# One metaformer block on one core: tokens ordered by pooled pixel, native fp32 QKV, token-major second norm, gates spread by transfers

### What is the reference?

```python
# x: (1, 96, 48, 48)
n = (x - mean_c) / sqrt(var_c + 1e-6)                       # over the 96 channels
qkv = einsum('bchw,oc->bohw', n, w_qkv) + b_qkv             # 288 channels
qkv = qkv.reshape(b, 288, 24, 2, 24, 2).max(axis=(3, 5))    # 2x2 max pooling
qkv = depthwise_conv3x3(qkv, w_dw) + b_dw                   # 9 taps a channel
q, k, v = split(qkv, 3)                                     # 8 heads x 12 channels x 576
q, k = q / norm(q), k / norm(k)                             # over the 576 pixels
attn = einsum('bhcn,bhdn->bhcd', q, k) * temperature        # 12 x 12 a head
out = sum(topk_softmax(attn, kk) @ v * a for kk, a in zip((6, 8, 9, 9), (a1, a2, a3, a4)))
out = gelu(out)
out = repeat(out, 2, 2)                                     # back to 48x48
x = x + einsum('bchw,oc->bohw', out, w_proj) + b_proj

t = tokens(x)                                               # 2304 x 96
n = layernorm(t, eps=1e-5)
probs = softmax(n @ gate_w + gate_b)                        # 4 experts
masked = probs * (one of the 2 largest);  masked /= masked.sum() + 1e-9
h = gelu(n @ w1[e] + b1[e])                                 # 96 -> 384, each expert
y = h @ w2[e] + b2[e]                                       # 384 -> 96
t = t + sum over e of masked[:, e] * y[e]
```

### What was edited?

- The host orders the tokens by pooled pixel: four neighbours of one pooling window lie side by side, in x, in its transposed copy and in the output.
- The QKV products and the key's convolution are native fp32 products, one for each three of before. All value taps are done by VectorE, which pools the values from a copy in SBUF.
- The attention's GELU writes each pixel four times; the projection is done a second time with the tokens on the partitions, and added to the transposed copy of x: the second norm reads that sum. The first three tiles are normalised by themselves, the other 15 together.
- The gate scores come from the same products (four more columns beside the projection's 96, and x times the centred gate weights), scaled by the norm's factor; their softmax is made of a tanh.
- The gates are transposed, written to a scratch tensor in HBM, and read back broadcast over 96 partitions. VectorE adds the projection into xs (channel-major); GpSimd adds all experts' outputs.
- In the first chunk the second product is native fp32, without a split. In the others ScalarE does the GELU twice, into the high part and into the whole one; VectorE makes the low part. The hardware loops are unrolled.

The diff, cut to its core:

```diff
+QKV_ORDER = ((K, 0), (Q, 0), (K, 1), (Q, 1), (V, 0), (V, 1), (K, 2), (Q, 2), (K, 3), (Q, 3), (K, 4), (Q, 4),
+             (K, 5), (Q, 5), (V, 2), (V, 3), (V, 4), (V, 5))
+WHOLE = (0, 1, 2, 3, 4, 5)
+KEPT = 4
...
         @block.sync
+            sp.wait_ge(gate_copied, 1)
+            sp.dma_start(scratch, gate_t[:, :]).then_inc(gate_out, 16)
+            sp.wait_ge(gate_out, 16)
+            for c in range(NCH):
+                rows = scratch[c * TPC * E:(c + 1) * TPC * E, :].rearrange("a b -> (a b)")
+                sp.dma_start(spread_gates(c),
+                             rows.unsqueeze(0).broadcast_to([C, E * CH])).then_inc(gb_in[c], 16)
...
         @block.gpsimd
-            for t in range(1, 9):
-                pool.wait_ge(vprod_done, t + 1)
-                if t >= 2:
-                    pool.wait_ge(v_ready, t - 1)
-                pool.tensor_tensor(vc[:, :], vc[:, :], v_buffer(t), ALU.add).then_inc(v_ready, 1)
+            for k in range(8, NT, 3):
+                normalise(k)
...
+            for i in range(E):
+                s = slice(i * HID, (i + 1) * HID)
+                pool.tensor_tensor(w1_lo[:, s], w1s[:, s], w1_hi[:, s].bitcast(F32), ALU.subtract).then_inc(w_lo, 1)
...
+            for i in range(E):
+                s = slice(i * HT * C, (i + 1) * HT * C)
+                pool.tensor_tensor(w2_lo[:, s], w2s[:, s], w2_hi[:, s].bitcast(F32), ALU.subtract).then_inc(w_lo, 1)
...
         @block.scalar
+            for c in range(NCH):
+                act.wait_ge(av_done, 1 + c // 3)
+                act.activation(pixels(cols(go, c)[0:C]), bank(c // 3, cols=C, at=c % 3 * C).unsqueeze(2).broadcast_to(
+                    [C, C, 4]), ACT.Gelu).then_inc(go_done, 1)
...
+                if n not in WHOLE:
+                    act.activation(cols(h_hi, n % HB, 2 * CH).rearrange("p (j n) -> p j n", n=CH), src, ACT.Gelu)
+                act.activation(cols(hf, n % HB, 2 * CH).rearrange("p (j n) -> p j n", n=CH), src,
+                               ACT.Gelu).then_inc(gelu_done, 1)
...
         @block.vector
+            dve.wait_ge(pool_done, 12)
+            for t in range(9):
+                taps(Q, qkc, t, q_tap)
+            dve.wait_ge(q_tap, 18)
+            q = qkc[:, 0:PIX]
+            ssq_q = mark(dve.scalar_tensor_tensor(sqj[:, :], q, 1.0, q, ALU.mult, ALU.mult, accum_out=ssq[:, 0:1]))
+            for h in range(2):
+                dve.wait_ge(v_copied, 3 * (h + 1))
+                dve.tensor_reduce(padded(V)[:, 1 + 12 * h:13 + 12 * h, 1:1 + POOL],
+                                  vraw[0:C, h * 3 * CH:(h + 1) * 3 * CH].rearrange("p (a b y) -> p a b y", a=12, y=4),
+                                  AX.X, ALU.max).then_inc(vpool_done, 1)
+            dve.wait_ge(vpool_done, 2)
+            for t in range(9):
+                taps(V, vc, t, v_tap)
...
+            def add_x(c):
+                dve.wait_ge(x2p_done, c + 1)
+                dve.tensor_tensor(cols(x2t, c, TPC * XW), bank(6 + c % 2, 128, TPC * XW), cols(xte, c, TPC * XW),
+                                  ALU.add).then_inc(x2t_added, 1)
...
+            def add_residual(c):
+                p = pr[:, c * C:(c + 1) * C].unsqueeze(2).broadcast_to([C, C, 4])
+                dve.tensor_tensor(pixels(cols(xs, c)), pixels(cols(xs, c)), p, ALU.add).then_inc(acc[c], 1)
+
+            def split(n):
+                if n in WHOLE:
+                    return
+                dve.wait_ge(gelu_done, n + 1)
+                s = slice(n % HB * 2 * CH, (n % HB + 1) * 2 * CH)
+                dve.tensor_tensor(h_lo[:, s], hf[:, s], h_hi[:, s].bitcast(F32), ALU.subtract).then_inc(h_split, 1)
...
         @block.tensor
+                pe.matmul(bank(QKV_BANKS[n % 6], cols=CH), pars[0:C1, P_QKV + g * C:P_QKV + (g + 1) * C], cols(xn, c),
+                          start=True, stop=True).then_inc(qkv_done, 1)
-                three(bank(QKV_BANKS[n % 6], cols=CH), par_hi[:, w], par_lo[:, w], cols(xn_hi, c),
-                      cols(xn_lo, c)).then_inc(qkv_done, 1)
...
+            def project(c):
+                pe.wait_ge(go_done, c + 1)
+                if c >= 2:
+                    pe.wait_ge(x2t_added, c - 1)
                 for t in range(TPC):
                     k = c * TPC + t
+                    ins = pe.matmul(bank(6 + c % 2, 128, XW, at=t * XW), go[:, k * 128:(k + 1) * 128], pars[:, P_PROJ:P_PROJ + XW], start=True,
+                                    stop=True)
+                ins.then_inc(x2p_done, 1)
...
-                pe.matmul(bank(6 + e % 2, cols=CH), sel_b[:, e * C:(e + 1) * C], cols(gateT, c),
-                          start=True, stop=True).then_inc(gb_done, 1)
...
+                    if n in WHOLE:
+                        ins = pe.matmul(o, w2s[:, w], hf[:, s], start=(t == 0), stop=(t == HT - 1))
+                    else:
+                        ins = three(o, w2_hi[:, w], w2_lo[:, w], h_hi[:, s], h_lo[:, s], start=(t == 0),
+                                    stop=(t == HT - 1))
```

More of the change, by code:

```diff
@@ L14 @@
 C = 96
+C1 = C + 1
 IMG = 48
@@ L30 @@
 NT = TOK // 128
-HALF = NCH // 2
 NPAIR = NH // 2
 LAG = 2
[L35 to L53, removed]
 HB = 3
 BANK = 512
+HP = PIX // 2
 TB = PIX // C
-HP = PIX // 2
+XW = C + E
 P_QKV = 0
 P_PROJ = P_QKV + 3 * C
-P_GATE = P_PROJ + C
+P_PG = P_PROJ + C
+P_PN = P_PG + E
+P_GATE = P_PN + C1
 P_DW = P_GATE + E
[L64 to L67, removed]
+P_BDW = P_DW + 27
+P_TEMP = P_BDW + 3
 P_A = P_TEMP + 1
@@ L74, with before, owner, owner2 @@
 K_BLK = K_ID + 128
-K_TRI = K_BLK + C
-K_END = K_TRI + DH * DH
-QKV_ORDER = [(g, c) for half in range(2) for g in (2, 1, 0) for c in range(half * HALF, (half + 1) * HALF)]
+K_THR = K_BLK + C
+K_CEN = K_THR + DH * DH
+K_GTHR = K_CEN + C
+K_BG = K_GTHR + E * E
+K_END = K_BG + E
+LN1_FIRST = 6
+XT_PIECES = (0, 3, 6, 12, 18)
+Q, K, V = 0, 1, 2
+QKV_ORDER = ((K, 0), (Q, 0), (K, 1), (Q, 1), (V, 0), (V, 1), (K, 2), (Q, 2), (K, 3), (Q, 3), (K, 4), (Q, 4),
+             (K, 5), (Q, 5), (V, 2), (V, 3), (V, 4), (V, 5))
+QKV_BANKS = (0, 1, 2, 3, 6, 7)
+TURN_BEFORE = {0: (0, 1), 6: (2,), 7: (3,), 9: (4,), 11: (5,)}
+WHOLE = (0, 1, 2, 3, 4, 5)
+KEPT = 4
+R_MAGIC = 1596536000.0
+R_C0 = 1.6056
+R_K = 0.375 ** 0.5
+IDLE_START = 18
+def before(n, group):
+    return sum((g == V) == (group == V) for g, _ in QKV_ORDER[:n])
+def owner(k):
+    return k % 3
+def owner2(k):
+    return (0, 1, 0)[k] if k < 3 else k % 3
+def owned(k, who, of):
+    return sum(of(i) == who for i in range(k + 1))
+def splits(n):
+    return sum(i not in WHOLE for i in range(n + 1))
 def finished(q):
     return tuple(e for e in range(E) if (HT * e + HT - 1) // 2 == q)
[L88 to L128, removed]
+def build(nc, x, xt, par, b1, w1, w2, const, scratch, out):
     ctx = ExitStack()
@@ L219, in build @@
+        gb = sb("gb", [C, (NCH - 2) * E * CH])
+        hf = sb("hf", [128, HB * 2 * CH])
         h_hi = sb("h_hi", [128, HB * 2 * CH], F32R)
         h_lo = sb("h_lo", [128, HB * 2 * CH], F32R)
+        go = vraw
         y0 = sb("y0", [C, KEPT * CH])
         yg = sb("yg", [C, E * CH])
[L225 to L228, removed]
@@ L256, in build @@
[L256 to L262, removed]
+        xt_in = [sem(f"xt_in{i}") for i in range(len(XT_PIECES) - 1)]
@@ new lines, in build @@
+        normed2 = [sem(f"normed2_{n}") for n in ("dve", "act", "pool")]
+        turned2, xn2_hi, xn2_lo = sem("turned2"), sem("xn2_hi"), sem("xn2_lo")
+        gs_done, tanh_done, gate_done, gate_turned, gate_copied, gate_out = (
+            sem(n) for n in ("gs_done", "tanh_done", "gate_done", "gate_turned", "gate_copied", "gate_out"))
+        gb_in = [sem(f"gb_in{c}") for c in range(NCH)]
+        l1_done, gelu_done, h_split, l2_done = (sem(n) for n in ("l1_done", "gelu_done", "h_split", "l2_done"))
@@ L263, in build @@
+        y0_done, kept_gated, y_gated = sem("y0_done"), sem("kept_gated"), sem("y_gated")
+        acc = [sem(f"acc{c}") for c in range(NCH)]
         out_done = sem("out_done")
@@ L389, in _ @@
-            pool.wait_ge(w_split, 3)
-            low(w2_lo[:, :], w2s[:, :], w2_hi[:, :], w_split)
-            pool.wait_ge(w_split, 4)
-            pool.wait_ge(gate_split, 1)
-            low(gate_r[:, E:2 * E], pars[:, P_GATE:P_GATE + E], gate_r[:, 0:E], gate_split)
-            pool.wait_ge(gate_split, 2)
-            pool.wait_ge(x_in, 16)
-            pool.wait_ge(proj_ready, 1)
-            for y in range(2):
-                xv, pv = x2_views(pr[:, :], HALF, NCH, y)
-                pool.tensor_tensor(xv, xv, pv, ALU.add).then_inc(x2_ready[1], 1)
@@ new lines, in _, with add_expert @@
+            pool.memset(xn_hi[C:C1, :].bitcast(F32), 1.0).then_inc(hl_rows, 1)
+            pool.memset(xn_lo[C:C1, :].bitcast(F32), 0.0).then_inc(hl_rows, 1)
+            pool.wait_ge(hl_rows, 2)
+            pool.wait_ge(ln2_rstd, 2)
+            for k in range(5, NT, 3):
+                normalise2(k)
+            def add_expert(c, e):
+                g = c * E + e
+                if g < KEPT:
```

(199 more changed lines are left out.)

1115 lines of the change are left out of this document (483 added, 632 removed).

### Where does the old version spend its time?

How to read it: one execution, slowest core, us unless ns; L and a number is a source line. 1 busy time by engine, 2 the same in 40 slices (tenths; PEclk the granted TensorE clock), 3 DMA queues, 4 the chain that set the end, 5 groups by cost and what they waited for, 6 DMA issues and landing times.

```text
span 181.7 us, 2582 instructions
## 1 busy us (share of the span) xinstructions
PE 144.6 (80%) x778; PEld 118.9 (65%) x781; DVE 142.8 (79%) x338; ACT 92.2 (51%) x161; POOL 77.3 (43%) x73
## 2 busy tenths in 40 slices
PE   7949999900059593977999959859999999999971
PEld 2416799900055252565998748659999999999960
DVE  0799799999996369999617937985678988889892
ACT  2456969330013110467429858713667667667640
POOL 8654847999700035043400343662252252242332
PEclk9996999995556759999999999956999999999998
DMA  5992000000000000000000000010100100100101
GB/s 175 277 223 59 0 4 2 0 0 0 0 0 0 0 4 2 0 0 0 0 4 0 2 0 0 0 32 5 32 0 0 32 0 0 32 0 0 32 0 32
DMA packets 3317, 4.32 MB, mean 24 GB/s; under 512 B 1758, under 2 KB 2955, under 8 KB 3212
## 3 DMA queue, kind: packets, MB, share of 16 engines
q1 hardware_dynamic: 2884, 2.68, 6.0%
q10 hardware_dynamic: 424, 1.53, 3.2%
HBM read 3.33 MB, written 0.88 MB: 23 GB/s over the span
## 4 chain that ended last, share of the span: by engine, by line
PE 49%; DVE 35%; DMA 4%; issue 3%; ACT 3%; POOL 3%; DVEq 0%; ACTq 0%; POOLq 0%
PE psum L855 12%; PE psum L857 11%; PE psum L856 11%; DVE qkc L703 11%; DVE pooled L690 4%; PE psum L836 4%; DMA xT<-xt 4%; DVE stats L637 3%; PE psum L986 2%; DVE h_lo L626 2%; DVE xnT L640 2%; PE psum L850 2%; DVE qkc L700 1%; ACT hf L518 1%; PE psum L925 1%
## 5 line engine op out<-in xcount | busy, mean ns | idle before, releaser
L626 DVE TENSOR_TENSOR h_lo<-hf,h_hi 128x768 fp32r<-128x768 f32 x36 | 45.6, 1268 | 7.9 <-ACT hf L518 7.2
L423 POOL TENSOR_TENSOR xs<-xs,yg 96x384 f32<-96x384 f32 x23 | 26.6, 1157 | 45.0 <-DVE yg L802 36.5
L518 ACT ACTIVATE hf<-psum 128x768 f32<-128x768 f32 x36 | 29.2, 810 | 10.1 <-PE psum L857 10.0
L855 PE MATMUL psum<-h_hi,w_hi 128*96 128x384 f32 x72 | 25.5, 354 | 5.3 <-DVE yg L799 2.9
L855 PE MATMUL psum<-xn_hi,w_hi 97*128 (+1 forms) x72 | 28.3, 393 | 0.2 <-ACT hf L518 0.2
L836 PE MATMUL psum<-idle_b 128*128 128x512 bf16 x71 | 23.2, 467 | 2.7 <-DVE idle_b L683 1.2
L857 PE MATMUL psum<-h_lo,w_hi 128*96 128x384 f32 x72 | 24.8, 344 | 0.0
L856 PE MATMUL psum<-h_hi,w_lo 128*96 128x384 f32 x72 | 24.7, 344 | 0.0
L856 PE MATMUL psum<-xn_hi,w_lo 97*128 (+1 forms) x72 | 24.7, 343 | 0.0
L857 PE MATMUL psum<-xn_lo,w_hi 97*128 (+1 forms) x72 | 24.7, 343 | 0.0
L703 DVE SCALAR_TENSOR_TENSOR qkc<-pooled,pars,qkc 96x288 f32<-96x288 f32 x16 | 20.8, 1367 | 0.0
(11 more groups left out here) (163 smaller groups left out, 281.6 us busy)
## 6 DMA issues: line engine op xcount, KB each, us to landing
xs<-x ACTq DMA_DIRECT2D x1, 864.0 KB, 10.4
out<-xs SPq DMA_DIRECT2D x6, 144.0 KB, 1.9
w1s<-w SPq DMA_DIRECT2D x1, 576.0 KB
w2s<-w SPq DMA_DIRECT2D x1, 576.0 KB, 13.0
xT<-xt SPq DMA_DIRECT2D x1, 432.0 KB, 4.4
xT<-xt ACTq DMA_DIRECT2D x1, 432.0 KB, 6.5
cst<-consts ACTq DMA_DIRECT2D x1, 184.0 KB, 4.0
pars<-par SPq DMA_DIRECT2D x1, 160.5 KB
```

The costliest lines, as they stand in the source:

```text
L423: pool.tensor_tensor(cols(xs, c), cols(xs, c), cols(yg, e), ALU.add).then_inc(acc_done, 1)
L518: act.activation(cols(hf, p % 2, 2 * CH).rearrange("p (j n) -> p j n", n=CH), src, ACT.Gelu).then_inc(gelu_done, 1)
L626: dve.tensor_tensor(lo, h, hi.bitcast(F32), ALU.subtract).then_inc(h_split, 1)
L855: pe.matmul(o, w_hi, m_hi, start=start, stop=False)
```

### How fast was the old version?

| | |
|---|---|
| time, median of 3 | 183.12 us (180.22 to 183.57) |
| the profiled execution | 183.48 us, span 181.7 us |
| mean granted TensorE clock | 0.902 of full speed |
| TensorE (PE) busy | 144.6 us, 80% |
| VectorE (DVE) busy | 142.8 us, 79% |
| ScalarE (ACT) busy | 92.2 us, 51% |
| GpSimd (POOL) busy | 77.3 us, 43% |
| chain that ended last | PE 49%, DVE 35%, DMA 4%, issue 3%, ACT 3%, POOL 3% |

### Did it help?

New time over old: 0.902, so faster.

The kernel after takes 163.7 us (median of 10 runs, 162.6 to 164.7) against 183.2 us (10 runs, 180.2 to 184.4). The ratio is 0.902, 95% interval 0.895 to 0.909: faster by 9.8%, 19.5 us. All ratios here compare the fast executions of both kernels, since some executions of one and the same kernel take a few per cent longer. The profiled execution took 164.6 us with a span of 162.7 us; of before it was 183.5 us with 181.7 us.

The account below looks back on a forecast made before the run. Before, VectorE was taken as the path to 83.4 us, then TensorE. Experts start at 71, then 81 (six chunks 75, native fp32 2, tail 4), plus 5 for VectorE's late first split: 157 us, range 148 to 168.

Parts of the forecast that it names:

- second stage: From attention times value to the first expert product: 21.9 us before, about 11 after, so the experts start at 71.
- First stage: Up to attention times value: norm 3 us quicker, value taps moved to VectorE; starts near 60 us against 61.5, no gain.
- Third stage: The experts: six chunks of 72 products 75 us, native fp32 in chunk 0 adds 2, tail 4, late VectorE 5.
- VectorE's lateness: In the experts' stage: VectorE is late for the first split, for which 5 us were added.
- The tail: In the experts' stage: 4 us added to the 75 us for six chunks.
- The rival: GpSimd still holds VectorE up (value taps 16 us more), late gates and norm cost 14: 187 us; slower given 0.03.

### Why was the prediction right in the time, and wrong in where it comes from?

The prediction was 157 us (148 to 168), from a path that starts the attention's product at 60 us and the experts at 71, and then 86 us. Measured: 61.9, 74.5 and 88.2 us of span, 163.7 us of time.

**The main cause of the measured gain** lies in the first three of the six chunks of experts: they take 42.4 us where they took 59.2, which is 16.8 of the 19.0 us of span. In the kernel before, TensorE did work and met waits there that were due in no later chunk: 36 gate score products in chunk 0 (4.0 us), the wait for the gates' parts in chunk 1 (1.9 us), and in chunk 2 a wait for a gating (2.9 us), with half clock during and behind it. Taken apart in the kernel before: with the computation behind the scores left out, chunk 1 fell from 18.2 to 15.2 us; with the score products left out too, and with them their wait for the last normalised chunk, chunk 0 fell from 21.7 to 17.1 us and the kernel took 173.4 us for 183.7; with chunk 2 alone taken out of the hardware loop, so that TensorE waited for the bank's copy and not for its gating, chunk 2 fell from 19.0 to 15.1 us and the kernel took 179.1 us for 183.0. All of it together, with the native product of chunk 0 and both GELUs on ScalarE, which add nothing beside it, gives 171.2 us, and 11.6 of the 18.3 us that the stage of experts gained. So much of the cause is shown; some 3 us more are the products that spread the gates, and the rest is open. The work for the gates is not all gone: in the kernel after, the products of x and the gate weights take 7.5 us ahead of the attention's product.

**The step that failed** is the account of the second stage, "Up to the first expert product at 83.4 us". That row is the first *second* product; the line is that of a helper which both products use. The first expert product was at 75.2 us. So "from there to the first expert product took 21.9 us … should need about 11" names a gain of 10.9 us that was not there: the stretch was 13.7 us and is 12.6. The stage behind was 106.5 us and not 98.3, and there the gain is 18.3 us, not 12. The prediction's sum adds lengths of the new kernel (60, 11 and 86 us), not gains, so the wrong border hardly touched the time; but the place and the cause of the gain were wrong. A row by operands (xn_hi or h_hi) would have told the products apart.

**Where the 6.7 us are** by which the prediction was low: 1.9 us up to the attention's product, 1.6 us from there to the experts (12.6 for 11), 2.2 us in the experts (88.2 for 86), 1.9 us of time outside the span (164.6 against 162.7), which the sum left out, less 0.9 us by which the profiled execution was longer than the median.

**First stage: no gain**, as predicted (60 against 61.5; measured 61.9), but by luck. Taps at 0.50 us: right (0.50 and 0.51 mean). The start of the taps was put 3 us earlier, at 26 us: the first product of QKV starts 6 us earlier (10.8 us and not 16.8), but the taps start at 28.1 us, 0.6 earlier than before (28.75). The native QKV products, in the order of the norm's tiles, last to 27 us, and a copy of three columns took 2.7 us and the first two taps 2.1 us each (0.42 for the same two of the value) while GpSimd was busy with weights and with memsets. Taps, pooling and waits together were put at 28 us and took 22.0 (28.1 to 50.1). What lies behind them, up to the attention's product, was put at 6 us and took 11.8, for the sum held nothing for the products of x and the gate weights: VectorE waits 5.3 us for TensorE to get through them. Issued before the attention scores instead, they make the kernel 158.2 us and not 163.7. So this term, put at nothing, cost 5.5 us, and the taps, put 6 us too high, hid it.

**Third stage**, term by term (six times 72 passes at 0.177 us are 76.3 us, where 75 was put): native fp32 in chunk 0, put at 2 us, cost 0.24 us more than three passes for each of six pairs, 1.5 us. Chunks 0 and 1, which hold 132 of the passes, take 29.6 us where these would need 23.3; less 1.5, that is 4.8 us for what the prediction called VectorE's lateness, 5 us. The size is right, the cause in part: TensorE stood idle for only 0.7 us of it, and most of the rest is its own work, the last projections and the turning back of the norm's tiles. The tail, put at 4, is 5.6 us (the last stretch of 20.4 us holds 84 passes, 14.8 us). The choice of the native product in chunk 0 was worth more than its price: with three passes and splits there again, the kernel takes 168.6 us, and TensorE waits 4.4 us for the first low part.

**The rival** (187 us) had gates by transfer arriving late. They are broadcast between 90 and 105 us (236 GB/s from 90.0 to 104.1), and TensorE has no wait for a gating afterwards. And the value taps took 0.51 us each and not 1.37: GpSimd has no instruction in the trace from 32.1 us to the second norm. Low clock did come, but ahead of the experts: 0.55 on average from 61.9 to 74.5 us, where the same stretch of the kernel before had 0.77; from the first expert product on it was 1.00.

### What carries over to other kernels?

Before a row of the chain is called a stage's border, look at its operands: a helper's line is no place in the program. In a pipelined stage, look first at the opening rounds against the steady ones (here 59 us for three chunks whose successors took 13.2 each): side work that is due only there, such as gates, and waits that a hardware loop forces to their general form, cost more than anything in the steady part. Work that is moved out of such a stage still needs a term where it lands: the gates' products cost 5.5 us ahead of the attention. A part that gains little alone can be needed in the rebuilt schedule: the native fp32 product saved 0.6 us of chunk 0 in the old kernel, and leaving it out costs 5 us in the new.

### What did the runs show of the hardware?

- A native fp32 product of 384 columns takes 0.64 us at full clock, and 0.52 us in three fp32r passes, 0.174 us each. The trace has two records for a native product, whose starts lie 0.322 us apart. The next fp32r pass is given a start right behind the last record's, but the pass behind it then comes 0.47 us later and not 0.174, so that the two products take 1.29 us, as the chain has them. TensorE's timeline of the kernel after, and its chain:

```profile
94.39 1.45 PE L979 MATMUL psum<-hf,w2s 128*96 128x384 f32 x4
95.38 0.64 PE L818 MATMUL psum<-xn_hi,w_hi 97*128 97x384 f32 x1
95.85 0.34 PE L819 MATMUL psum<-xn_hi,w_lo 97*128 97x384 f32 x1
```

```profile
94.55 1.29 PE psum L979 x4
95.84 0.18 PE psum L818
```

  The Trainium skill, FP8 and Floating Point Precision, TensorE Precision Notes, gives true fp32 four passes through the array. The trace agrees nearly: a native product takes 3.7 times one fp32r pass. What it saves is the two split operands, for 0.12 us a product.
- VectorE's instructions can be held for microseconds while GpSimd works. The accumulating taps of the kernel before are one instruction, 16 times; line 703 while GpSimd adds and subtracts, and from where its last large instruction has ended (48.7 us) (ns min/median/max, first and last start):

```profile
L703 DVE SCALAR_TENSOR_TENSOR qkc<-pooled,pars,qkc x9: 506/1674/5018, 31.2 to 46.1; 96x288 f32<-96x288 f32 x9
L703 DVE SCALAR_TENSOR_TENSOR qkc<-pooled,pars,qkc x7: 502/503/504, 48.9 to 51.5; 96x288 f32<-96x288 f32 x7
```

  In the kernel after a copy of three columns took 2.7 us and a single-input tap 2.1 us against 0.42, the tap during a GpSimd memset of 2.0 to 2.2 us. The Trainium skill, GPSIMD Engine Reference, Specifications, says that GpSimd shares its SBUF interfaces with VectorE, with contention where VectorE has two SBUF inputs or a two-port mode. The trace agrees for the accumulating taps, which have two SBUF inputs; in which mode the single-input ones ran, it does not show. No run took GpSimd's work away by itself.
- The same wait of 2.9 us, for a gating in chunk 2, was met by the clock in three ways. In the kernel before TensorE stood still up to 120.1 us, and the granted clock was full to 119.0 us, then half until about 125.7. In the run with the native product alone it stood still up to 115.8 us, and the clock was full to 117 us and half from about 117.5. In the run without score products it stayed at 1.00. Why one falls and the other doesn't is open.
